# Query rounding and a causal limit from VectorE to Pool, and routing steps from one stage to another

## The edit

Five things change. Pool, not VectorE, copies the latent queries of two heads into `qr` (rounding them). The limit on the latent exponentials is no longer a minimum with a table of zeros and 1e30 on VectorE but a selection by position (`affine_select`, a zero where the query comes before the key) on Pool, and the table is not loaded. TensorE's rank products move from head 1 of the direct stage to step 11 of the projections, into bank `ps[6]`. VectorE's positions move from head 1 of the direct stage to chunk 13 of the projections, its gates from head 4 to chunk 15. ScalarE's orders do not change; `gate_exp` stays after head 3 of the direct stage. Waits follow.

```diff
+            def rounded(b, g):          # Pool
+                wait(pool, qke, 16 * b + 9 + 2 * (g // 2))
+                wait(pool, m1d, 16 * b + 2 * max(g - 1, 0))
+                pool.nop(nofuse=True)
+                nc.gpsimd.tensor_copy(qr[:, g % 2, :, :], qt[:, 2 * g:2 * g + 2, :]).then_inc(rrd, 1)
+            def causal(b, after):
+                for h in range(H):
+                    wait(pool, ex1, 16 * b + h + 1)
+                    pool.nop(nofuse=True)
+                    a = ex[:, h % (2 * G), 0:2 * P].rearrange("p (a q) -> p a q", a=2)
+                    nc.gpsimd.affine_select(a, a, [[0, 2], [1, P]], ALU.is_ge, zero, 0, -1).then_inc(exm1, 1)
+                    after.get(h, lambda: None)()
             with pool.Fori(1, last) as b:
-                power2(b - 1)
+                causal(b, {6: lambda: power2(b - 1)})
                 rope_sums(b + 1)
+                for g in range(H // 2):
+                    rounded(b + 1, g)
                 scatter_slots(b - 1)
...
             def project_v2(b):
                 wait(pe, v1d, 2 * b + 2)
-                wait(pe, pst, 6 * b - 9)
...
+                def before_pv0():
+                    wait(pe, sd, b + 1)
+                    if ranked is not None:
+                        wait(pe, pst, 6 * ranked - 3)
...
-            def route_ranks(r, after_p1):
+            def route_ranks(r, kept, o):
                 wait(pe, ohd, r + 1)
-                if after_p1 is not None:
-                    wait(pe, v1d, after_p1)
-                mm(ps[1][:, 0:NE], upb[:, :], ohb[:, 0, :], True, True)
+                if kept is not None:
+                    wait(pe, of1, kept)
+                mm(o[:, 0:NE], upb[:, :], ohb[:, 0, :], True, True)
...
-                    after = next_mha(b + 1)
                     if not first:
-                        after[1] = lambda: route_ranks(b - 1, 2 * b + 4)
-                    stage_t2(b, max1(b + 1), after)
+                        after[11] = lambda: route_ranks(b - 1, b + 1, ps[6])
+                    stage_p1(b + 1, after)
+                    stage_t2(b, max1(b + 1), next_mha(b + 1), None if first else b)
...
             def stage_m1(b, after):     # VectorE
                 for h in range(H):
-                    if h % 2 == 0 and 2 <= h < H - 2:
-                        rounded(b, h // 2 + 1)
                     maxima(b, h, h, negm1, m1d, mx1)
...
-            def causal(b, h):
-                wait(dve, ex1, 16 * b + h + 1)
-                a = ex[:, h % (2 * G), 0:2 * P].rearrange("p (a q) -> p a q", a=2)
-                nc.vector.tensor_tensor(a, a, seen[:, 0:1, :].broadcast_to([P, 2, P]), ALU.min).then_inc(exm1, 1)
             def stage_m2(b, after):
                 for h in range(H):
-                    causal(b, h)
                     maxima(b, h, (h % 2) * (H // 2) + h // 2, negm2, m2d, mx2)
...
-                    stage_p1(b + 1, {1: normalise, 7: kept, 12: lambda: rounded(b + 1, 0),
-                                     14: lambda: rounded(b + 1, 1)})
-                    after = splits(b + 1)
+                    after = {1: normalise, 7: kept}
                     if not first:
-                        after[1] = lambda: positions(b - 1)
-                        after[4] = lambda: gates(b - 1)
-                    stage_m1(b + 1, after)
+                        after[13] = lambda: positions(b - 1, ps[6])
+                        after[15] = lambda: gates(b - 1)
+                    stage_p1(b + 1, after)
+                    stage_m1(b + 1, splits(b + 1))
```

More of the change, by code:

```diff
@@ L56 @@
 BIG = -1e30
-BOUND = 1e30
 IT = FF // P
@@ L92, in build @@
 def build(nc, x, w_cols, w_dq, w_uqr, w_dkv, w_ukv, w_out, w_o, w_ln1, w_ln2, w_r, w_experts,
-          cosines, sines, ident, mask, mask_t, seen_t, upper, route_c, slots, out):
+          cosines, sines, ident, mask, mask_t, upper, route_c, slots, out):
     ctx = ExitStack()
@@ L171, in build @@
         kt = sb("kt", [P, H, S], F32, early)
-        seen = sb("seen", [P, 1, P], F32, late)
         idb = sb("idb", [P, P], BF16, late)
@@ L509, in _ @@
             nc.gpsimd.tensor_tensor(rms1[:, :], msq[:, :], mhalf[:, :], ALU.pow).then_inc(rmd, 1)
+            for g in range(H // 2):
+                rounded(0, g)
             def power2(r):
@@ L521, in scatter_slots @@
                                                      meta[:, t, k, :], None).then_inc(msc, 16)
+            def causal(b, after):
[5 more added lines that the diff above has]
+                    after.get(h, lambda: None)()
+            zero = nc.gpsimd.to_reg(0.0)
+            causal(0, {})
             rope_sums(1)
+            for g in range(H // 2):
+                rounded(1, g)
             pool.wait_ge(s_slot, 16)
             with pool.Fori(1, last) as b:
-                power2(b - 1)
+                causal(b, {6: lambda: power2(b - 1)})
                 rope_sums(b + 1)
+                for g in range(H // 2):
+                    rounded(b + 1, g)
                 scatter_slots(b - 1)
-            power2(last - 1)
+            causal(last, {6: lambda: power2(last - 1)})
             scatter_slots(last - 1)
@@ L784, in stage_t1, with stage_t2 @@
                 return heads(b, scores1, st1, ex1, exm1, pv1, ov1, v1, before_h0, lambda: wait(pe, x2d, b), max2(b), after)
-            def stage_t2(b, max_head, after):
+            def stage_t2(b, max_head, after, ranked):
                 def before_h0():
@@ L790, in before_h0 @@
                     wait(pe, v2d, b + 1)
-                heads(b, scores2, st2, ex2, ex2, pv2, ov2, v2, before_h0, lambda: wait(pe, sd, b + 1), max_head,
-                      after)()
+                def before_pv0():
+                    wait(pe, sd, b + 1)
+                    if ranked is not None:
+                        wait(pe, pst, 6 * ranked - 3)
+                heads(b, scores2, st2, ex2, ex2, pv2, ov2, v2, before_h0, before_pv0, max_head, after)()
             def next_mha(b):
@@ L815, in route_logits @@
                 i.then_inc(lgd, 1)
-            def route_ranks(r, after_p1):
+            def route_ranks(r, kept, o):
                 wait(pe, ohd, r + 1)
-                if after_p1 is not None:
-                    wait(pe, v1d, after_p1)
-                mm(ps[1][:, 0:NE], upb[:, :], ohb[:, 0, :], True, True)
[L823 to L826, removed]
+                if kept is not None:
+                    wait(pe, of1, kept)
+                mm(o[:, 0:NE], upb[:, :], ohb[:, 0, :], True, True)
+                mm(o[:, NE:2 * NE], upb[:, :], ohb[:, 1, :], False, False)
+                mm(o[:, NE:2 * NE], oneb[:, :], ohb[:, 0, :], False, True)
+                mm(o[:, 2 * NE:3 * NE], oneb[:, :], ohb[:, 0, :], False, False)
+                mm(o[:, 2 * NE:3 * NE], oneb[:, :], ohb[:, 1, :], False, True).then_inc(rnk, 1)
             def batch(b, first, more):
@@ L844, in after_first @@
                         max_t(b, negm2, mx2, mtr2)
-                    stage_p1(b + 1, {0: after_first, 1: to_tokens, 4: back, 7: project,
-                                     17: lambda: project_qk2(b + 1, 0)})
-                    after = next_mha(b + 1)
+                    after = {0: after_first, 1: to_tokens, 4: back, 7: project,
+                             17: lambda: project_qk2(b + 1, 0)}
                     if not first:
-                        after[1] = lambda: route_ranks(b - 1, 2 * b + 4)
-                    stage_t2(b, max1(b + 1), after)
+                        after[11] = lambda: route_ranks(b - 1, b + 1, ps[6])
+                    stage_p1(b + 1, after)
+                    stage_t2(b, max1(b + 1), next_mha(b + 1), None if first else b)
                 else:
@@ L855, in batch @@
                     closing = dict(zip((0, 3, 5), close1(b)))
-                    closing[1] = lambda: route_ranks(b - 1, None)
-                    stage_t2(b, lambda h: None, closing)
+                    closing[1] = lambda: route_ranks(b - 1, None, ps[1])
+                    stage_t2(b, lambda h: None, closing, None)
             pe.wait_ge(s_lr, 16 * 4)
@@ L864, in _ @@
                 if m == 1:
-                    pe.wait_ge(s_k, 16 * 8)
+                    pe.wait_ge(s_k, 16 * 7)
                     transpose_x(0)
@@ L947, in _ @@
             route_logits(last)
-            route_ranks(last, None)
+            route_ranks(last, None, ps[1])
             rows_transpose(0)
@@ L965, in _ @@
             for dst, src in ((idf[:, :], ident), (mask_f[:, 0, :], mask), (mask_f[:, 1, :], mask_t),
-                             (seen[:, 0, :], seen_t), (cos_t[:, :, :], cosines), (sin_t[:, :, :], sines),
+                             (cos_t[:, :, :], cosines), (sin_t[:, :, :], sines),
                              (up_f[:, :], upper), (rc[:, :], route_c[:, 0:C_OWN])):
@@ L997, in _ @@
                                      scale=ln1[:, m:m + 1]).then_inc(wfh, 1)
-            act.wait_ge(s_k, 16 * 8)
+            act.wait_ge(s_k, 16 * 7)
```

(27 more changed lines are left out.)

## The computation

```python
xn = layernorm(x)
# latent branch: 16 heads, 16 plain + 64 rotary dimensions each
q = concat(q_c, rope(q_r)); k = concat(k_c, rope(k_r))
s = softmax(q @ k.T * SCALE + causal) @ v ; s = s @ w_out.T
# direct branch: 16 heads of 16 dimensions
h = softmax(causal(q2 @ k2.T * 0.25)) @ v2 ; y = xn + h @ Wo.T
xm = rmsnorm(y); top2, idx = top_k(xm @ Wr.T, 2); probs = softmax(top2)
moe = sum over the two experts of probs * Wd(silu(Wg xm) * (Wu xm))
out = x + s * silu(y + moe)
```

## Where the time went without the edit

| | before |
|---|---|
| median of 3 runs | 967.04 us (961.9 to 968.8) |
| the profiled execution | 966.75 us, span 964.9 us |
| PE busy | 842.2 us (87%) |
| DVE busy | 655.9 us (68%) |
| ACT busy | 502.6 us (52%) |
| POOL busy | 285.8 us (30%) |
| mean granted TensorE clock | 0.947 |
| chain that ended last | PE 53%, DVE 14%, DMA 14%, issue 13%, POOL 3% |

### Its profile

One profiled execution on the slowest core, in us unless ns is written; L12 is line 12 of the kernel. 1 busy time (PEld: TensorE's weight loads), 2 busy tenths in 40 slices (PEclk: granted clock), 3 DMA queues, 4 the chain that ended last, 5 costly groups with the idle time before them and its releaser, 6 DMA issues.

```text
span 964.9 us, 20067 instructions
## 1 busy us (share of the span) xinstructions
PE 842.2 (87%) x6688; PEld 752.6 (78%) x6688; DVE 655.9 (68%) x2335; ACT 502.6 (52%) x1091; POOL 285.8 (30%) x282
## 2 busy tenths in 40 slices
PE   5889999999999999999999999976169999998980
PEld 3768988887887797897888788855169999998980
DVE  4877677667757857867766776763237877777754
ACT  3435365356346355536536535634046767677651
POOL 5520300330221141042033023101314565645641
PEclk9968999999999999999999999999588999999995
DMA  9000000000000000000000000030145677779836
GB/s 276 1 1 1 13 2 24 14 1 13 12 11 2 23 11 2 22 12 1 23 12 1 12 12 11 2 134 32 35 147 175 194 226 212 217 231 334 248 52 185
DMA packets 40159, 70.88 MB, mean 73 GB/s; under 512 B 10946, under 2 KB 35138, under 8 KB 37122
## 3 DMA queue, kind: packets, MB, share of 16 engines
q1 hardware_dynamic: 29074, 57.39, 17.7%
q0 software_dynamic: 9856, 12.13, 6.5%
q10 hardware_dynamic: 1152, 0.49, 0.3%
HBM read 55.25 MB, written 14.81 MB: 73 GB/s over the span
## 4 chain that ended last, share of the span: by engine, by line
PE 53%; DVE 14%; DMA 14%; issue 13%; POOL 3%; ACT 1%; DVEq 0%; SPq 0%; POOLq 0%; ACTq 0%
PE ps L575 41%; DMA expert_rows<-yo,slot_of 11%; PE ps L668 5%; PE ps L705 3%; DVE ps L1400 2%; DVE ps L1403 2%; POOL expert_rows L552 1%; PE ps L601 1%; DVE negm L1403 1%; DVE negm L1400 1%; POOL xg L541 1%; PE ps L610 1%; DMA w_ukv_raw<-in_w_ukv 1%; DMA xg<-x_normalised,slot_of 1%; PE ps L805 1%
## 5 line engine op out<-in xcount | busy, mean ns | idle before, releaser
L1094 ACT ACTIVATE ex<-ps 128x384 f32<-128x384 f32 x256 | 125.2, 494 | 133.0 <-PE ps L575 131.6
L575 PE MATMUL ps<-qt,kt 128*128 128x256 f32 (+1 forms) x768 | 164.2, 324 | 4.5 <-issue 3.2
L505 POOL TENSOR_TENSOR tok<-tok,swp 128x256 f32<-128x256 f32 x128 | 97.3, 760 | 219.1 <-DVE swp L1355 218.1
L1400 DVE CUSTOM_DVE_ANT_0 ps<-ps,mask 128x128 f32<-128x128 f32 x256 | 76.8, 300 | 75.3 <-PE ps L575 47.5
L1403 DVE CUSTOM_DVE_ANT_0 ps<-ps,mask 128x256 f32<-128x256 f32 x256 | 119.4, 466 | 0.7
L575 PEld LDWEIGHTS ps<-qt,kt 128*128 128x128 f32 x768 | 110.0, 194 | 11.9 <-issue 7.2
L1234 DVE TENSOR_TENSOR wel<-raw,weh 128x768 fp32r<-128x768 f32 x92 | 88.2, 958 | 35.6 <-ACT weh L962 35.6
L552 POOL DMA_INDIRECT expert_rows<-yo,slot_of x46 | 78.5, 1706 | 105.2 <-DMA expert_rows<-yo,slot_of 55.6
L575 PE MATMUL ps<-wh,xth 128*128 128x320 f32 (+2 forms) x352 | 96.8, 358 | 5.4 <-DVE wl L1234 2.8
L1351 DVE TENSOR_TENSOR tok<-ps,cos_t 128x320 f32<-128x320 f32 x128 | 62.8, 491 | 53.0 <-PE ps L575 48.2
L962 ACT ACTIVATE qt<-ps 128x512 f32<-128x512 f32 (+1 forms) x96 | 57.0, 594 | 61.3 <-PE ps L668 54.7
(11 more groups left out here) (164 smaller groups left out, 1973.9 us busy)
## 6 DMA issues: line engine op xcount, KB each, us to landing
raw<-in_w_experts SPq DMA_DIRECT2D x23, 1536.0 KB, 7.2
mla_branch<-s_b SPq DMA_DIRECT2D x8, 256.0 KB, 2.1
expert_rows<-xn SPq DMA_DIRECT2D x8, 256.0 KB, 2.2
x_normalised<-otk SPq DMA_DIRECT2D x8, 256.0 KB, 2.1
xr<-in_x SPq DMA_DIRECT2D x1, 2048.0 KB, 14.9
s_tok<-mla_branch SPq DMA_DIRECT2D x1, 2048.0 KB, 14.3
w_cols_raw<-in_w_cols SPq DMA_DIRECT2D x1, 1792.0 KB, 15.9
x<-expert_rows SPq DMA_DIRECT2D x3, 512.0 KB, 5.2
```

Of the source, the lines that this page charges most:

```text
L505: nc.gpsimd.tensor_tensor(t, t, swp[:, n % 2, :, :], ALU.add).then_inc(tokd, 1)
L575: return nc.tensor.matmul(o, a, m, start=start, stop=stop, skip_group_check=True, **k)
L1094: nc.scalar.activation(ex[:, h % (2 * G), :], ps[4 + h % 2][:, P:4 * P], ACT.Exp, scale=scale).then_inc(ex_, 1)
L1400: nc.vector.tensor_tensor_reduce(out=o[:, 0:P], in0=o[:, 0:P], in1=mask2[:, 1, :], scale=-1.0, scalar=-2.0 * BIG, op0=ALU.add, op1=ALU.min ...
```

## Measured

Slower: a run takes 1.8% more time than it did.

Before took 967.61 us and after takes 984.87 us, medians of ten runs each; the ratio is 1.0185 with a 95% interval of 1.0158 to 1.0211. The change makes the kernel 17 us slower.

A forecast was written before the change was run, and what follows sets the result against it. TensorE was taken as full in the projections and nearly so in latent attention (24.16 of 25.50 us). 1.8 + 1.5 - 0.5 = 2.8 us a batch, 19.6 us over seven batches, gave 948 us, 8 in 10 between 936 and 962.

The forecast's parts named there:

- three stage terms: Per batch: 1.8 us gained in latent attention, 1.5 us gained in direct attention, 0.5 us lost late in the projections.
- The stand at the gates: Start of direct attention: gates wait for ScalarE's exponential, issued at 362.49; first maximum moves from 360.72 to about 363.2.
- most of that stall, about 0.9 us, stays: Direct attention: of TensorE's 1.42 us stand behind VectorE, about 0.9 us remains after positions leave.
- 1.5 us of gain: Direct attention, per batch: positions leave, part of the stall goes, and six roundings (2.5 us of VectorE) leave.
- 1.8 us of gain: Latent attention, per batch: sixteen minimum operations (6.8 us) leave VectorE; taken from a range of 1.3 to 2.5 us.
- TensorE's own pace: Latent attention: about 1 us a head plus values and transposes, estimated at some 23 us for the stage.
- 0.5 us of loss: Late in the projections, per batch: the moved positions delay a product, costing 0.5 us.
- Pool's pace: Attention stages: selections at 0.84 us (sixteen, 13.4 us) and roundings at up to 1.7 us fit the slack on Pool.
- The way to the other side: Gates hold VectorE at direct attention's start and Pool operations exceed 2 us: about 985 us; slower by over 1% had 0.08.

## Afterwards

### Why the prediction was wrong

I forecast 948 us, faster, and the kernel took 984.87 us against 967.61 before, slower. The forecast was a sum of three stage terms, times seven batches; the routing steps that move are in six of them, and one stage, the transposes, had no term at all.

**The main cause.** The gates of a batch were moved to the end of the projections, but the exponential that they read was left behind head 3 of direct attention on ScalarE. VectorE runs its list in order, so it stood 6.2 us in every one of six batches, with the first row maxima behind it; TensorE, which needs a score bank back from these maxima, then stood 2.6 us where it had stood 1.4, and went on at half clock in five of the six, where it had in three. With the gates alone put back, the rest of the change in place, the kernel took 961.03 us and direct attention 18.99 us a batch in place of 22.92. With the gates left where they are and the exponential made in the projections, it took 960.15 us. With the routing steps moved and nothing on Pool, it took 985.59 us, 1.0193 of before where the whole change is 1.0185: the whole loss.

**The stand at the gates: mechanism seen, size missed.** The prediction said that the gates would wait for the exponential and hold the first maximum back about 2.5 us. That was right: it came 1.72 us into the stage before and 4.32 us after. The step that failed is the one behind it, "most of that stall, about 0.9 us, stays" and 1.5 us of gain. TensorE's stand did not shrink from 1.42 to 0.9 us, it grew to 2.6. I had set the delay of VectorE against a stand that had a cause of its own: the positions had held the third maximum, and the gates now held the first, so that TensorE stood at its third raw score instead of its fifth. The stand also came with the clock, for which the forecast had nothing: direct stages of the kernel after took 21.35 us in the one batch without a dip, against 20.62 before, and 22.7 to 24.1 in the others. The term was to be 1.5 us of gain a batch and measured 1.5 us of loss (21.42 to 22.92 us). Without the stand the gain would have been there: with the gates put back the stage took 18.99 us, 1.6 below a stage of before without a dip.

**Latent attention: right mechanism, too large.** For latent attention, relieved of VectorE's sixteen minimum operations, I took 1.8 us of gain; it gave 0.53 (24.41 to 23.88 us). The first reason is a badly cut window. I read 25.5 us for the stage from round numbers, and cut at TensorE's own events it is 24.4 us. My estimate of TensorE's own pace, some 23 us, was close to the 23.57 us that the stage takes once nothing disturbs it, so 0.85 us was to be had. Where one engine is busy 23.48 of 24.42 us, taking 6.8 us of work from another cannot give more than the rest.

**The turn of the loop: left out.** The transposes, for which the forecast had nothing, went from 5.26 to 5.98 us and took more than the latent gain. With the selections and roundings alone on Pool, the kernel took 966.69 us, ratio 1.0003 (0.9977 to 1.0029), and the transposes 5.89 us. Pool ran its roundings first and its four slot scatters behind them, which put these across the turn of the loop, where VectorE restarts; its gap there, 2.2 to 2.4 us before, was 2.7 to 3.4. The six roundings that left VectorE in direct attention gave nothing by themselves: its stages without a clock dip took 20.63 to 20.79 us, and 20.62 before. With the whole change and the exponential made in the projections, issuing the scatters between the roundings took a batch from 76.83 to 76.01 us, the transposes to 5.25 us and the kernel from 960.15 to 954.96 us (0.9841 to 0.9956 of before, from four runs). Holding the scatters of the kernel before at the turn lengthened the gap there too, to 2.5 to 3.3 us, though the whole kernel's 967.92 us cannot be told from before.

**The projections: direction right, three times too small.** I counted 0.5 us of loss a batch late in the projections, where the positions delay a product; it was 1.53. The routing move alone costs 1.29 of it (26.90 to 28.19 us), the move to Pool alone 0.35. Of the first, TensorE's wait of 0.87 us for a rotary product of VectorE that now comes behind the positions is the largest part, and its rank products, which came in from direct attention, add an estimate of 0.2 us: 0.56 us pass from the start of the transposes ahead of them to the next projection product, and 0.35 elsewhere. The positions also ran slower there, which the rows of before could not show: their two small products of one-hot rows and offsets took 0.73 us together in place of 0.25, as one of Pool's rotary sums ran beside them. The 0.35 us is a wait for VectorE's routing step near the start of the stage, 0.74 to 0.77 us in place of 0.4, in every kernel with the move to Pool.

**Pool's pace was no trouble.** I had allowed 0.84 us for a selection and up to 1.7 us for a rounding; they took 0.413 and 0.613 us. The way to the other side that I gave, about 985 us, had the measured number in it, but by two conditions. One, the gates holding VectorE at the start of direct attention, was met and was enough; the other, Pool at over 2 us an operation so that both attention stages run at its pace, was not met and was not needed. That the number met the measured one is luck.

**What stays open.** How the 1.29 us of the routing move in the projections divides between ranks and positions was read, not isolated, and some 0.2 us of it was not placed. The 0.35 us that the move to Pool costs there was placed, at a wait of 0.46 to 0.48 us inside VectorE's top two, but not explained. How the scatters lengthen VectorE's restart is argued below.

### What to carry to other kernels

When a step is moved earlier, move what makes its input as well: look up, on every engine, where the producer of each value that it reads stands in that engine's order, and ask what stands behind the step on its own engine. A step of 0.7 us that waits 6 us is worth nothing to shorten and all to place. Before an engine is relieved, cut the stage at the bounding engine's own events and take its idle time there as the most that can come back; and look at what slides along on the engine that takes the work, here four scatters that slid onto the turn of a loop.

### What the runs showed of the hardware

VectorE's restart at the turn of a loop takes 2.2 to 2.4 us here with no scatter near, and 2.5 to 3.4 us with four indirect scatters of Pool across it (128 packets of the software queue in 6 us); two instruction packets took 0.7% of the DMA engines' time in the first case and 2.3% in the second. Where the loop is first entered, with no jump back and no scatter yet, the gap was 0.92 us in every kernel, with 4.83 us for the transposes, and in the kernel before no instruction packet ran from 145 to 148 us, around that gap. The Trainium skill, in "Runtime: NRT & Kernel Launch", section "Instruction fetch mechanics", says that a taken branch whose target is not among the pages at hand "forces a DMA fetch of the target page before execution can continue"; the trace agrees, with instruction packets at the turns and none at the first entry, and 1.3 us between the gap without a jump and the shortest with one. That the fetch is what the scatters delay is argued from the shares, not isolated.

A small product on VectorE with both inputs in SBUF ran until the Pool operation beside it ended. The timeline of the kernel after:

```profile
359.55 0.74 POOL L503 TENSOR_TENSOR tok<-tok,swp 128x256 f32<-128x256 f32 x1 [0.60 <-DVE swp L1379]
...
359.67 0.73 DVE L1539 TENSOR_TENSOR posx<-oh,pose 128x16 f32<-128x16 f32 x2
```

The two products took 0.73 or 0.74 us in all six batches after and 0.25 us in all six before, where no Pool operation ran. The Trainium skill, in "SBUF — State Buffer", section "SBUF: two separate sides", says that VectorE operations with two SBUF inputs and Pool operations that read SBUF take a shared pair of ports as a lock, for the whole instruction; the trace agrees, since the first of the two products took 0.65 us and ended when Pool's sum did, at about 360.3.

TensorE's stand of 1.42 us in all six batches before was followed by a fall to 0.50 of the clock in three of them, at 208, 286 and 365 us, and one of 2.6 us after in five of six. The length of the stand alone does not order them: with only the routing steps moved, 2.6 us was followed by a fall in four of six batches, and with only the move to Pool, 1.7 us in one of six. With the exponential of the gates made early, and with the gates put back, there is no such stand, and no direct stage of these batches fell below 1.00.
